# Mixed values in DRAM by token in group, head, group: 8 KB store pieces, eight loads for each head

**Profile.** The page is one execution under the profiler, slowest core; times in us unless marked ns, Lnnn a source line. Parts: engine busy times, 40 slices in busy tenths (PEclk is TensorE's granted clock), DMA queues, the critical chain, the costliest instruction groups (busy, mean ns, idle before and its releaser), DMA issues. The chain is left out here.

```text
span 4340.2 us, 84067 instructions
## 1 busy us (share of the span) xinstructions
PE 3827.9 (88%) x34059; PEld 2478.5 (57%) x34059; DVE 3523.5 (81%) x4934; ACT 3181.4 (73%) x5230; POOL 69.3 (2%) x47
## 2 busy tenths in 40 slices
PE   4479999999999979999999984699999999999777
PEld 2226666666666746656566662256666666666655
DVE  6759999999999748888888847589999999998565
ACT  3369898888989558877788842488889898988322
POOL 0000000000000000000000000000000000000011
PEclk8779999999999979999999987889999999999888
DMA  4852333323232100000000007813332323232200
GB/s 114 224 147 37 49 42 46 41 39 50 39 50 33 18 20 1 2 1 1 1 1 2 1 16 208 227 23 45 44 45 39 51 38 48 39 46 22 58 1 10
DMA packets 578753, 208.41 MB, mean 48 GB/s; under 512 B 495920, under 2 KB 553392, under 8 KB 578368
## 3 DMA queue, kind: packets, MB, share of 16 engines
q1 hardware_dynamic: 578368, 203.04, 25.9%
HBM read 114.72 MB, written 88.08 MB: 47 GB/s over the span
## 5 line engine op out<-in xcount | busy, mean ns | idle before, releaser
L973 DVE TENSOR_TENSOR prob<-prob 128x1024 f16<-128x1024 f32 x1024 | 1348.6, 1365 | 136.0 <-ACT prob L870 131.5
L864 ACT ACTIVATE fold<-psum 128x512 f16<-128x512 f32 x2048 | 1202.0, 610 | 184.5 <-PE psum L753 158.4
L784 PE MATMUL psum<-vpack,prob 128*128 128x129 f16 x8192 | 1137.3, 220 | 46.8 <-DVE prob L973 44.0
L786 PE MATMUL psum<-vpack,prob 128*128 128x129 f16 x8192 | 1133.2, 220 | 0.0
L870 ACT ACTIVATE prob<-psum 128x1024 f32<-128x1024 f32 x1024 | 1050.7, 1031 | 22.4 <-PE psum L767 22.1
L784 PEld LDWEIGHTS psum<-vpack,prob 128*128 128x128 bf16 x8192 | 797.2, 98 | 235.7 <-DVE prob L973 118.9
L786 PEld LDWEIGHTS psum<-vpack,prob 128*128 128x128 f16 x8192 | 802.2, 98 | 205.4 <-issue 1.5
L753 PE MATMUL psum<-qkv 128*128 128x512 f16 x2048 | 799.6, 394 | 68.1 <-ACT fold L864 65.3
L767 PE MATMUL psum<-qkv 65*128 65x512 f16 x2048 | 782.3, 382 | 0.0
L766 PE MATMUL psum<-qkv 128*128 128x512 f16 x2048 | 777.9, 380 | 2.7 <-ACT prob L870 2.5
L959 DVE TENSOR_TENSOR fold<-fold 128x2048 f16<-128x2048 f16 (+2 forms) x768 | 599.0, 780 | 68.9 <-ACT fold L864 51.4
(11 more groups left out here) (216 smaller groups left out, 4323.4 us busy)
## 6 DMA issues: line engine op xcount, KB each, us to landing
qkv<-qk_dram SPq DMA_DIRECT2D x108, 256.0 KB, 4.8
qkv<-qk_dram SPq DMA_DIRECT2D x336, 64.0 KB, 4.2
pv_dram<-arena SPq DMA_DIRECT2D x32, 512.0 KB, 4.4
qk_dram<-fold SPq DMA_DIRECT2D x32, 512.0 KB, 5.3
v_dram<-arena SPq DMA_DIRECT2D x16, 1024.0 KB, 6.8
vpack<-v_dram SPq DMA_DIRECT2D x32, 512.0 KB, 6.9
o_dram<-o_now SPq DMA_DIRECT2D x128, 128.0 KB, 2.2
arena<-o_dram SPq DMA_DIRECT2D x128, 128.0 KB
```

The costliest lines, as they stand in the source:

```text
L784: pe.matmul(o_ps[:, b, 0:2 * D + 1], p_hi(i)[:, cols], v, start=kt == 0 and b % 2 == 0, stop=False, skip_group_check=True)
L786: mm = pe.matmul(o_ps[:, b, 0:2 * D + 1], p_lo(i)[:, cols], v, start=False, stop=kt == NT - 1, skip_group_check=True)
L864: act.activation(fold[:, gr % 2, i % 2, kc * QC:(kc + 1) * QC], work[p % 2], ACT.Copy, scale=1.0 / MAX_UNIT).then_inc(sem["work_copied"], 1)
L973: dve.tensor_tensor(p_lo(i), prob[:, i % PB, :], p_hi(i), ALU.subtract).then_inc(sem["lo_done"], 1)
```

**Old kernel.**

- median of 3 runs (lowest, highest): 4344.5 us (4337.72, 4346.48)
- profiled execution: its time, its span: 4341.89 us, 4340.2 us
- busy PE / VectorE (DVE) / ScalarE (ACT): 3827.9 (88%) / 3523.5 (81%) / 3181.4 (73%) us
- mean granted TensorE clock: 0.948 of full speed
- DMA packets, bytes: 578753, 208.41 MB; under 512 B 495920

**Reference program.**

```python
def _L0_ffn_ref(x, Wq, Wk, Wv, Ws, Wd, Wo):      # 16 heads of 64, 8 experts, top 2
    q = jnp.einsum('btc,hdc->bhtd', x, Wq)
    k = jnp.einsum('btc,hdc->bhtd', x, Wk)
    gate_v = jnp.einsum('btc,hec->bthe', x, Ws)
    w, sel = jax.lax.top_k(gate_v, K)
    wsig = jax.nn.sigmoid(w)
    oh = jax.nn.one_hot(sel, E, dtype=x.dtype)
    mix_v = jnp.einsum('bthk,bthke->bthe', wsig, oh)
    proj_v = jnp.einsum('btc,edc->bted', x, Wv)
    v = jnp.einsum('bthe,bted->bhtd', mix_v, proj_v)      # the mixed values
    scores = jnp.einsum('bhid,bhjd->bhij', q * scale, k)
    probs = jax.nn.softmax(scores, axis=-1)
    attn = jnp.einsum('bhij,bhjd->bihd', probs, v)
    ...
```

**Modification.** The values' scratch tensor in DRAM changes its order from token, head to token in group, head, group. What one partition of the staging tile stores is then one contiguous piece of 32 groups (8 KB) where it was 32 pieces of 256 B. A head's load becomes eight transfers, one for each place of a token in its group, each into every eighth partition; its pieces stay 256 B. The count that PE waits for follows.

```diff
-        v_dram = scratch("v_dram", (T, H, 2 * D))
+        v_dram = scratch("v_dram", (GT, H, NG8, 2 * D))
...
                     sp.wait_ge(sem["vals_split"], past["vals_split"] + UB * (u + 1))
-                    sp.dma_start(v_dram[u * 2 * P:(u + 1) * 2 * P].rearrange("(g t) h c -> (t h) g c", t=GT),
+                    sp.dma_start(v_dram[:, :, u * UG:(u + 1) * UG, :].rearrange("t h g c -> (t h) g c"),
                                  v_st[:, s].rearrange("p g w d -> p g (w d)")).then_inc(v_stored[s], 16)
...
                     def load_values(n):
-                        sp.dma_start(vpack[:, n % 2, :, 0:2 * D], v_dram[:, n, :].rearrange("(n p) c -> p n c", p=P)).then_inc(v_loaded[n % 2], 16)
+                        for t in range(GT):
+                            sp.dma_start(vpack[t::GT, n % 2, :, 0:2 * D],
+                                         v_dram[t, n].rearrange("(n g) c -> g n c", g=P // GT)).then_inc(v_loaded[n % 2], 16)
...
                         if kk == 0 and i == 0:
-                            pe.wait_ge(sem[f"v_loaded{slot}"], past[f"v_loaded{slot}"] + 8 * n + (8 if slot else 16))
+                            pe.wait_ge(sem[f"v_loaded{slot}"], past[f"v_loaded{slot}"] + 16 * GT * (n // 2 + 1))
...
-... ("v_loaded", 16 * H // 2),
+... ("v_loaded", 16 * GT * H // 2),
```

More of the change, by code:

```diff
@@ L1055, in switch_attention @@
                 for name, total in (("pv_stored", 32 * UNITS // 2), ("mix_stored", 64), ("pv_loaded", 16 * UNITS // 2),
-                                    ("bd_loaded", 16 * GT * UNITS // 2), ("v_stored", 16 * UNITS // 2), ("v_loaded", 16 * H // 2),
+                                    ("bd_loaded", 16 * GT * UNITS // 2), ("v_stored", 16 * UNITS // 2), ("v_loaded", 16 * GT * H // 2),
                                     ("a_loaded", 64 + 128 * (H // 2 - 1)), ("b_loaded", 32 + 112 * (H // 2 - 1)), ("o_stored", 16 * 2 * H)):
```

**Effect.** Run time stayed within half a per cent, down by 0.19%.

| | before | after |
|---|---|---|
| median (lowest, highest), 10 runs each | 4338.76 us (4336.98, 4346.48) | 4330.97 us (4330.03, 4336.42) |
| span of the profiled execution | 4340.2 us | 4329.3 us |

The ratio is 0.9981, with a 95% interval of 0.9972 to 0.999: faster by about 0.2%, some 8 us. (The three runs known at first had a median of 4344.5 us; seven more brought it to 4338.76 us.)

A forecast was written before the change was run, and what follows sets the result against it. The prediction took the front part to follow VectorE and the PE and ACT chain, with nearly full DMA ending few waits. Savings of 1.3 + 0.9 + 1.2 + 3.0 = 6.4 us from 4344.5 us gave 4338 us, range 4322 to 4347 us.

The forecast's parts named there:

- Waits for a slot of the staging tile: Front part, both layers: ACT's waits of 2.17 and 1.82 us for a store of values shrink, saving 1.3 and 0.9 us.
- The end of the front part: ACT's waits of 6.68 and 8.51 us for last query and key stores shrink to about 5.5 us, saving 1.2 and 3.0.
- Everything else in the front part: The rest of the front part follows VectorE and the chain through PE and ACT, which stores don't hold; no saving counted.
- The heads: Eight load issues per head add some 4.2 us of SP queue, 134 us over 32 heads, none on the path.
- the 19 us: Slower side, in the heads: 0.6 us of SP issue exposed in each of 32 heads, giving 4357 us; slower 0.10.
- The sum: Both front parts: 1.3 + 0.9 + 1.2 + 3.0 = 6.4 us saved, 0.15% of 4344.5 us, likeliest time 4338 us.

**Why the prediction was nearly right.**

An expert-attention layer has a front part, which projects and mixes the values and stores them, and sixteen heads behind it. The main cause of the gain: a store of 1 MB of mixed values went to DRAM as 4,096 pieces of 256 B and now goes as 128 pieces of 8 KB, and the DMA engines are done with it sooner. Median landing fell from 6.8 to 5.1 us, and the DMA share at the end of the first front part from 0.97 to 0.77. With the changed store alone the kernel took 4331.76 us, ratio 0.9983 to the kernel before, against 0.9981 for the whole change; with the new order in DRAM but pieces of 256 B it took 4338.22 us, ratio 0.9996. Both front parts together became 8.8 us shorter in the trace.

The Trainium skill, page "DMA: Bandwidth & Descriptors", section "Specifications", sets 512 B as the least transfer for the full rate. The trace agrees in direction: at 256 B the stretch from 220 to 260 us moved 288 GB/s at a share of 0.97, at 8 KB 297 GB/s at 0.77, stores of queries and keys included; no run here has 512 B itself.

Point by point:

- **Waits for a slot of the staging tile.** ACT writes mixed values into one of two slots and waits until an earlier store from it has landed. The prediction took 1.3 and 0.9 us as saved behind the last of these waits in each layer, from VectorE's idle time of 2.08 us against an ordinary 0.77 us. After, VectorE is idle for 0.90 us in that place; against the instructions ahead of the wait, those behind it moved up by 1.2 us in the first layer and 0.8 us in the second. Right. The kernel before has one more such wait in each layer, of 3.87 and 1.92 us, which the prediction doesn't name. Both are gone too, without a gain: VectorE was busy with the choice of experts until long after them, and its next mixing instruction starts no earlier against those ahead of the wait.
- **The end of the front part.** ACT waits there for the last stores of queries and keys. The prediction put both waits at about 5.5 us after (4.3 us of landing and 1.2 us of issue), 1.2 and 3.0 us less. They became 5.11 and 5.14 us, 1.57 and 3.37 us less. Right, a little small; its two parts were both too large, as in the first layer the last two stores landed in 3.2 us and took 0.4 us of issue each. Where only the last two value stores were moved behind these stores, with all pieces at 256 B, the same waits were 5.14 and 5.13 us, so it was the 2 MB of short pieces queued ahead of them that stretched them. In the changed kernel the SP queue waits for VectorE ahead of the last stores (4.3 us in each layer), so it is no longer behind with its work. About 5.1 us is no fixed floor: with the changed store and one load of 512 KB for each head instead of eight, both waits were 5.69 us; why was not tried.
- **Everything else in the front part.** The prediction held that the rest follows VectorE and the chain through PE and ACT, which the stores don't touch. This step missed a term. PE is idle during the slot wait, and the clock granted to it just behind was 0.72 in both layers, a mean between 1.2 and 2.4 GHz, where the changed kernel keeps 1.00. The projections that follow then started later still: by ACT's last copy ahead of the end wait the changed kernel had gained another 1.4 us there in the first layer and 1.1 us in the second. Over twelve cases (two layers each of the kernels before and after and of the four altered ones) the link holds: where PE was idle for 1.78 to 2.31 us in that place the clock behind was 0.72 (six cases), where it was idle for 0.95 to 1.53 us it was 1.00 (six). One case parts the clock from the slot wait: with the last values stored last and pieces of 256 B, the first layer still had a slot wait of 1.58 us, the clock behind was 1.00, and the further gain on the kernel before was the same 1.4 us. This is a link seen in all traces and not a run that set the clock by itself. The Trainium skill, page "TensorE: Matmul & The Clock Gate", Part 1, describes such a gate, throttled unless activity releases it; these rows agree with that.
- **The heads.** The prediction expected no cost from eight issues of the SP queue where one stood. The eight loads alone, on the old store, gave 4337.96 us, ratio 0.9996 (0.9987 to 1.0004). Right; the 19 us that it named as the price if the issues held back other transfers did not come. The sixteen heads of one layer took 1225.3 to 1227.6 us with the old loads and 1225.7 to 1227.8 us with the new ones, so the 1.7 and 1.5 us more in the two layers of the changed kernel's trace are not tied to the loads.
- **The sum.** 6.4 us were predicted. The slot waits (2.0), the clock behind them (2.5) and the end waits (4.9) add up to 9.4 us. Ahead of the last slot wait the changed kernel's trace is 0.2 us shorter in the first layer and 0.8 us longer in the second, which leaves the 8.8 us by which both front parts became shorter; the median fell by 7.8 us. So the missed clock term is the larger part of what the prediction lacked, and the end waits' 0.7 us the rest; that 6.4 lies as near to 7.8 as it does is in part luck. The predicted 4338 us against the measured 4330.97 us also carries a starting level that was too high: 4344.5 us by three runs, 4338.76 us by ten.
- **What the profiles add by chance.** The two profiled executions differ by 10.9 us in span, more than the medians. Some 4.0 us of it lie at the start of the causal layer, which the change doesn't touch: 36.76 us before, 32.73 us after, and 34.2 to 34.4 us in the four altered kernels with either kind of store.

Front parts vary by about 2 us between executions (210.6 to 213.2 us with the order of stores of before and 256 B pieces, six cases), but none of them reaches the four with 8 KB pieces (207.5 to 209.6 us). Part of that spread goes with the granted clock where mixing starts again behind VectorE's choice of experts: in the second layer it was 0.85 before (2745 to 2752 us) and 0.64 after (2738 to 2745 us), and the changed kernel lost 1.4 us there. What sets the clock there was not tried.

**What to carry to other kernels.**

When a transfer is made cheaper, look for who waits for it and behind it: here the gain came from the next stores in the queue (end waits) and from the staging slot that came free sooner, and both could be read off ACT's timeline ahead of the change. Look also at what the next engine does meanwhile: 5.8 us of slot waits behind which VectorE had other work went away without a gain. Price such a wait by the landing time of the same transfer where the queue is emptier, and ask also what a wait that idles PE does to the granted clock behind it. A difference of some us between two single traces can be the clock of another stage: compare the stage over several kernels before it is put down to the change.

**What the runs showed of the hardware.**

- The number of packets is the check on the length of pieces: 63488 fewer with the changed store alone, exactly 16 stores x (4096 - 128). With a gap between the tokens the same order in DRAM goes out in 256 B pieces again (582340 packets, where the changed kernel has 518851).
- The issue of a transfer can take the issuing engine much longer than usual where much is queued ahead of it. A store of values took the SP queue 0.49 us at the median before; right behind another store of 256 B pieces, at a DMA share of 0.98 over 240 to 246 us, it took 6.1 us. With 8 KB pieces the longest was 1.2 us, though there the SP queue waits 2.5 us for VectorE ahead of the second store of such a pair, so the two cases differ in more than the pieces.
- An issue on SP took about 0.6 us at the median whether it loaded 512 KB into 128 partitions (600 ns) or 64 KB into 16 (609 ns).
- In six cases PE stood idle for 1.8 to 2.3 us within the mixing, and its granted clock over the next 6 us was 0.72; in the two layers of the kernel before, ACT's copies behind it lost 1.4 and 1.1 us against the changed kernel, whose clock was 1.00 there. In six cases where PE stood idle for 0.95 to 1.53 us, the clock stayed at 1.00.
